# Attention values turned through DRAM, and a top-2 routed stage with its weight copy moved ahead and its expansion split 128 + 64

### Which function is being tuned?

```python
h = x + attention(rms_norm(x, norm1_w), w_qkv, w_out)     # 12 query heads, 3 key/value heads, 64 wide, rotary, causal
moe_in = rms_norm(h, norm2_w).reshape(B * S, HID)         # 1088 x 192
# moe_ffn, E = 16, TOPK = 2, FF = 384:
probs = jax.nn.softmax(x2d @ w_router, axis=-1)
vals, idx = jax.lax.top_k(probs, TOPK)                    # then normalised to sum 1 -> combine
for e in range(E):
    gate, up = jnp.split(x2d @ w_gate_up[e], 2, axis=-1)
    out = out + combine[:, e:e + 1] * ((jax.nn.silu(gate) * up) @ w_down[e])
...
# the last layer's ffn, 4 experts, the best one alone:
h = jax.nn.gelu(jnp.einsum('bte,neh->nbth', x, W1) + b1[:, None, None, :], approximate=False)
y = jnp.einsum('nbth,nhe->nbte', h, W2) + b2[:, None, None, :]
```

### What does the change do?

In the attention stage the values are projected with the tokens on partitions, written to DRAM per chunk and read back per head group as `vt`, with a row of zeros as padding; the 8 transposes of each group, their eviction on ScalarE and their places in the bank rotation go. In the last chunk the early router products stand between the steps of the weighing, no longer together.

In the top-2 stage the 192 features of an expansion are cut in 128 and 64 instead of 96 and 96. The weights' last 64 features lie on partitions 0 to 63 for the gate half and 64 to 127 for the up half, so the four last products (two halves of the tile, gate and up) each use 64 rows and 64 columns of the array. Rows are transposed as 128 and 64 features, the 64 a second time by a product onto the upper partitions. VectorE copies 1152 elements per partition of the second expert (before 1536, on 96 partitions) and 384 of the first. Three experts' weights are loaded at the start (before 7) and the other 13 after the first rows have come, with two experts in flight (before one). In both routed stages TensorE does the expansion of tile i + 2 at the end of turn i (before: of tile i + 1 at its start) and loads both expert numbers at the start of the turn; VectorE copies the weights before it multiplies the gate.

```diff
...
+            def write_values(c):
+                sp.wait_ge(taken, NT * (c + 1))
+                for u in range(2):
+                    sp.dma_start(v_rows[c, 128 * u:128 * (u + 1)], vtok[:, c % 2, u * D:(u + 1) * D]).then_inc(v_written, 16)
+                for m in range(2):
+                    sp.dma_start(v_rows[c, 256:CW, m * HD:(m + 1) * HD],
+                                 vtok[SLOT * (m + 1) - (CW - 256):SLOT * (m + 1), c % 2, 2 * D:2 * D + HD]).then_inc(v_written, 16)
+
+            def read_values(c):
+                sp.wait_ge(v_written, 64 * (c + 1))
+                if c >= 2:
+                    sp.wait_ge(filled, fill_of(GPC * (c - 1) - 1, 5) + 1)
+                for g in range(KVH):
+                    sp.dma_start(vt[SLOT * g:SLOT * g + N + 1, c % 2],
+                                 bass.AP(v_rows.tensor, c * (CW + 1) * D + g * WD, [[D, N + 1], [N * D, IC], [1, WD]])).then_inc(v_in[c % 2], 16)
...
+                    for u in range(2):
+                        for a in range(2):
+                            nc.tensor.matmul(to[:, u * D:(u + 1) * D], chunk(x2, c)[:, a, 128 * u:128 * (u + 1)], wv[:, a], start=a == 0, stop=a == 1)
+                    for a in range(2):
+                        for m in range(2):
+                            last = nc.tensor.matmul(to[SLOT * m:SLOT * (m + 1), 2 * D:2 * D + HD], chunk(x2, c)[:, a, CW - SLOT:CW],
+                                                    wv[:, a, m * HD:(m + 1) * HD], start=a == 0, stop=a == 1)
                 last.then_inc(projected, 1)
 
...
+                    if u == 4 and g % GPC == 0:
+                        pe.wait_ge(v_in[c % 2], 16 * KVH * (c // 2 + 1))
+                    to = bank(g, u)
                     for i in range(4):
                         for e in range(2):
-                            last = nc.tensor.matmul(to[e * WD:(e + 1) * WD, i * R:(i + 1) * R], vt[:, g % 2, 4 * j + i, :],
+                            last = nc.tensor.matmul(to[e * WD:(e + 1) * WD, i * R:(i + 1) * R], vt[:, c % 2, (g % GPC) * GI + 4 * j + i, :],
                                                     pt[:, g % 2, e, 4 * j + i, :], start=True, stop=True)
                 last.then_inc(filled, 1)
 
             def project_out(c, parts):
-                pe.wait_ge(moved, fill_of(GPC * c + GPC - 1, 6) + 1)
...
                     weigh(2 * c, u)
                     if more:
                         project(c + 1, 2 + u)
+                    elif u < ROUTED:
+                        env.route_early(pe, router, x2, 0, u, u + 1)
                 if not more:
-                    pe.wait_ge(router.small_in, 16)
                     pe.wait_ge(n2.ready, 2 * c)
-                    env.route_early(pe, router, x2, 0, 0, EARLY)
                 for u in range(6):
+                    if not more and ROUTED + u < EARLY:
+                        env.route_early(pe, router, x2, 0, ROUTED + u, ROUTED + u + 1)
                     weigh(2 * c + 1, u)
                     if more and 8 + u < NT:
                         project(c + 1, 8 + u)
                 project_out(c, (0,))
                 if more:
                     scores(2 * c + 2)
...
+    KU = [128 if top2 else HD + 1, HD]
+    REST, KT = D - 128, 128 if top2 else HD
     assert 2 * TL >= (T * K + E * (HT - 1)) // HT and TL >= 6
     END = (TL - 1) % 2
     with ExitStack() as ctx:
...
             room = [w[:].rearrange("p a t -> p (a t)") for w in env.whole]
-            up_copy = [r[0:HD, 0:2 * FN2].rearrange("p (a f) -> p a f", a=2) for r in room]
-            down_copy = [r[:, 2 * FN2:2 * FN2 + NH * D].rearrange("p (j d) -> p j d", d=D) for r in room]
+            UP = FN2 + BW
+            up_copy = [r[:, 0:UP] for r in room]
+            down_copy = [r[:, UP:UP + NH * D].rearrange("p (j d) -> p j d", d=D) for r in room]
+            low_copy = [r[:, UP + NH * D:UP + NH * D + BW] for r in room]
             tile_cmp = spare[0:1, K * NR * LISTS * TL:K * NR * LISTS * TL + 2 * TL * E].rearrange("p (i e) -> p i e", e=E)
             at_lane = experts.wd[:, E - 4:E].rearrange("p e j d -> p (e j d)").rearrange("p (k t r) -> p k t r", k=K, t=NR)
...
         def _(sp):
-            FIRST = 7
+            FIRST = 3 if load_experts else E
             if load_experts:
...
                 for p in range(2):
                     sp.wait_ge(x_in[p], 16)
-            for e in range(FIRST, E):
-                experts.load(sp, range(e, e + 1))
-                sp.wait_ge(w_in[e], experts.loaded)
-                sp.sem_inc(w_ready, 1)
+            for e in range(FIRST, E + 1):
+                if e < E:
+                    experts.load(sp, range(e, e + 1))
+                if e > FIRST:
+                    sp.wait_ge(w_in[e - 1], experts.loaded)
+                    sp.sem_inc(w_ready, 1)
             for p in range(2):
...
             def turn_x(i, p):
                 pe.wait_ge(x_in[p], i_half(i, p) * 16 + 16)
                 wait(pe, x_moved, i)
-                for a in range(2):
-                    last = nc.tensor.transpose(ps[0][0:HD, a * RT:(a + 1) * RT], xs[:, p, a * HD:(a + 1) * HD], env.ident)
+                if top2:
+                    nc.tensor.transpose(ps[0][:, 0:RT], xs[:, p, 0:128], env.ident)
+                    nc.tensor.transpose(ps[0][0:REST, RT:2 * RT], xs[:, p, 128:D], env.ident)
+                    last = nc.tensor.matmul(ps[0][REST:, RT:2 * RT], xs[:, p, 128:D], env.ident, start=True, stop=True)
+                else:
+                    for a in range(2):
+                        last = nc.tensor.transpose(ps[0][0:HD, a * RT:(a + 1) * RT], xs[:, p, a * HD:(a + 1) * HD], env.ident)
                 last.then_inc(x_turned, 1)
 
-            def expert(i):
-                return pe.value_load(tile_expert[0:1, bass.ds(i * 2, 1)], min_val=0, max_val=E - 1)
-
-            def up(i, p):
-                e = expert(i)
-                pe.wait_ge(w_ready, e + 1)
+            def expert(i, loaded=False):
+                e = pe.value_load(tile_expert[0:1, bass.ds(i * 2, 1)], min_val=0, max_val=E - 1)
+                if loaded:
+                    pe.wait_ge(w_ready, e + 1)
+                return e
+
+            def up(i, p, e):
                 pe.wait_ge(x_moved, i + 1)
                 pe.wait_ge(up_copied, i + 1)
-                for u in range(2):
-                    if top2:
-                        wait(pe, hid_ready if u else acted, i - 1)
-                    else:
-                        wait(pe, acted, i * 2 + (u - 3))
+                if top2:
+                    wait(pe, hid_ready, i - 1)
+                    for u in range(2):
+                        to, cut = ps[2 + 2 * p + u], slice(u * BW, (u + 1) * BW)
+                        nc.tensor.matmul(to[0:HT, 0:BW], xf[:, p, 0, 0:HT], wu[:, bass.ds(e, 1), cut].rearrange("p e f -> p (e f)"),
+                                         start=True, stop=False)
+                        nc.tensor.matmul(to[HT:RT, 0:BW], xf[:, p, 0, HT:RT], up_copy[p][:, cut], start=True, stop=False)
+                    for u in range(2):
+                        to, rest = ps[2 + 2 * p + u], slice(u * REST, (u + 1) * REST)
+                        nc.tensor.matmul(to[0:HT, 0:BW], xf[rest, p, 1, 0:HT], low_copy[p][rest], start=False, stop=True)
+                        nc.tensor.matmul(to[HT:RT, 0:BW], xf[rest, p, 1, HT:RT], up_copy[p][rest, FN2:], start=False, stop=True).then_inc(up_ready, 1)
+                for u in range(0 if top2 else 2):
+                    wait(pe, acted, i * 2 + (u - 3))
                     for a in range(2):
                         nc.tensor.matmul(ps[2 + 2 * p + u][0:HT, 0:BW], xf[0:KU[a], p, a, 0:HT],
                                          wu[0:KU[a], bass.ds(e, 1), a, u * BW:(u + 1) * BW].rearrange("p e f -> p (e f)"),
...
             turn_x(0, 0)
             turn_x(1, 1)
-            up(0, 0)
+            up(0, 0, expert(0, True))
+            up(1, 1, expert(1, True))
 
             def body(i, p, ahead):
-                if ahead >= 1:
-                    up(i + 1, 1 - p)
+                later = not isinstance(i, int) or i >= 1
+                e_down = expert(i - 1) if later else None
+                e_up = expert(i + 2, True) if ahead >= 2 else None
                 turn_hidden(i, p)
                 if ahead >= 2:
                     turn_x(i + 2, p)
-                if not isinstance(i, int) or i >= 1:
-                    down(i - 1, 1 - p)
+                if later:
+                    down(i - 1, 1 - p, e_down)
+                if ahead >= 2:
+                    up(i + 2, p, e_up)
 
             tiles_loop(pe, body)
-            down(TL - 1, END)
+            down(TL - 1, END, expert(TL - 1))
             if norm_out:
...
                 return dve.value_load(tile_expert[0:1, bass.ds(i * 2 + m, 1)], min_val=0, max_val=E - 1)
 
             def copy_up(i, p):
+                first = expert(i, 0) if top2 else None
                 e = expert(i, 1)
```

(108 more changed lines are left out.)

### What did one profiled run look like?

How to read it: one execution, slowest core, us unless ns; L and a number is a source line. 1 busy time by engine, 2 the same in 40 slices (tenths; PEclk the granted TensorE clock), 3 DMA queues, 4 the chain that set the end, 5 groups by cost and what they waited for, 6 DMA issues and landing times. The chain is left out here.

```text
span 850.9 us, 17292 instructions
## 1 busy us (share of the span) xinstructions
PE 782.4 (92%) x6291; PEld 529.9 (62%) x6292; DVE 450.2 (53%) x918; ACT 367.6 (43%) x790; POOL 180.4 (21%) x191
## 2 busy tenths in 40 slices
PE   6999889899998889999989879998999899998997
PEld 4666567677775534444448556765579577765564
DVE  5667577877753623334349676774011466744231
ACT  2376543554442033333425575443332355432553
POOL 0461113635500134444200002000000020001242
PEclk9999999999988999999999999999999999998999
DMA  9031100000003977411134001666000026502111
GB/s 317 6 42 22 22 2 2 1 1 2 1 2 86 256 187 189 106 37 37 29 94 107 2 1 17 147 139 148 0 1 2 0 41 153 135 2 97 44 45 36
DMA packets 79249, 54.29 MB, mean 64 GB/s; under 512 B 52967, under 2 KB 72713, under 8 KB 79181
## 3 DMA queue, kind: packets, MB, share of 16 engines
q1 hardware_dynamic: 71644, 41.26, 20.4%
q0 software_dynamic: 3520, 7.87, 3.3%
q10 hardware_dynamic: 4016, 4.23, 1.5%
HBM read 44.88 MB, written 8.46 MB: 63 GB/s over the span
## 5 line engine op out<-in xcount | busy, mean ns | idle before, releaser
L80 PE MATMUL banks<-con 128*128 128x512 f32 (+1 forms) x230 | 99.7, 547 | 2.9 <-DVEq L2292 1.4
L1989 PE MATMUL banks<-moe_wu,moe_xf 96*64 x200 | 69.5, 492 | 11.8 <-issue 8.3
L1992 PE MATMUL banks<-x,moe_xf 96*64 96x384 f32 x200 | 69.6, 492 | 0.0
L80 PEld LDWEIGHTS banks<-con 128*128 128x128 f32 x230 | 41.9, 197 | 30.2 <-issue 26.9
L155 ACT ACTIVATE ln_sq<-x 96x544 f32<-96x544 f32 x32 | 20.9, 655 | 85.7 <-DVE x L147 85.6
L1989 PEld LDWEIGHTS banks<-moe_wu,moe_xf 96*64 96x64 f32 x200 | 25.4, 136 | 46.2 <-issue 46.2
L2315 DVE TENSOR_TENSOR moe_hid<-banks,moe_gs 128x384 f32<-128x384 f32 x25 | 13.9, 558 | 71.5 <-PE banks L1992 68.6
L689 PE MATMUL banks<-x,a_wqkv 96*96 96x272 f32 x192 | 48.0, 395 | 0.0
L2164 POOL DMA_INDIRECT moe_xs<-moe_x_rows,moe_taken x25 | 29.2, 1169 | 78.0 <-PE banks L1972 56.6
L1217 DVE TENSOR_TENSOR a_kx<-a_k,con 96x1632 f32<-96x1632 f32 x21 | 38.7, 1850 | 7.9 <-ACT a_k L994 7.7
L165 PE MATMUL banks<-ln_sq,con 96*96 96x272 f32 x128 | 35.9, 403 | 4.0 <-ACT ln_sq L155 3.9
(11 more groups left out here) (426 smaller groups left out, 1880.5 us busy)
## 6 DMA issues: line engine op xcount, KB each, us to landing
moe_wu<-in_moe_up SPq DMA_DIRECT2D x16, 576.0 KB, 5.0
f_w<-in_f_e SPq DMA_DIRECT2D x10, 576.0 KB, 9.0
moe_wd<-in_moe_down SPq DMA_DIRECT2D x16, 288.0 KB, 5.7
patch_px<-in_patches SPq DMA_DIRECT2D x4, 768.0 KB, 11.5
a_vt<-a_v_rows SPq DMA_DIRECT2D x72, 36.0 KB
a_v_rows<-a_vtok SPq DMA_DIRECT2D x24, 96.0 KB, 2.0
f_wu<-in_f_up SPq DMA_DIRECT2D x4, 576.0 KB
f_wd<-in_f_down SPq DMA_DIRECT2D x4, 576.0 KB
```

The costliest lines, as they stand in the source:

```text
L80: self.nc.tensor.matmul(self.ps[bank][:, 0:width], self.ident, self.con[:, 0:width], start=True, stop=True)
L1989: nc.tensor.matmul(ps[2 + 2 * p + u][0:HT, 0:BW], xf[0:KU[a], p, a, 0:HT], wu[0:KU[a], bass.ds(e, 1), a, u * BW:(u + 1) * BW].rearrange("p ...
L1992: last = nc.tensor.matmul(ps[2 + 2 * p + u][HT:RT, 0:BW], xf[0:KU[a], p, a, HT:RT], up_copy[p][0:KU[a], a, u * BW:(u + 1) * BW], start=a = ...
```

### How long did it take before?

| | before |
|---|---|
| time, median of 3 runs | 855.83 us (851.4 to 861.41) |
| the profiled execution: its time, its span | 852.73 us, 850.9 us |
| PE busy | 782.4 us, 92% |
| PEld, DVE, ACT, POOL busy | 529.9, 450.2, 367.6, 180.4 us |
| top-2 routed loop, 300 to 421 us of the span: PE, DVE, ACT, POOL busy | 109.59, 44.40, 45.94, 47.40 us of 121 |
| end of the attention stage, 200 to 268 us: PE, DVE, ACT, POOL busy | 65.24, 37.44, 25.82, 17.89 us of 68 |
| granted TensorE clock over the span; in the routed loop | 0.986; 1.00 |

### What happened to the run time?

The edit saved 3.4% of the run time.

The changed kernel takes 827.89 us (median of 4 runs, 823.73 to 843.1) beside 854.4 us for the kernel before (851.4 to 861.41): a ratio of 0.9662 with a 95% interval of 0.9579 to 0.9746. One of the four runs, 843.1 us at a mean granted clock of 0.963, is left out of the ratio as disturbed. The profiled execution took 827.48 us, its span is 825.6 us.

The account below looks back on a forecast made before the run. It took the top-2 loop to be bound by a cycle of expansion, gate, weight copy and next expansion, not TensorE alone. 855.8 - 20 (top-2) - 5 (attention) - 1 (top-1), with a few microseconds lost to new waits: 832 us, range 821 to 844.

Parts of the forecast that it names:

- The weight copy binds the loop, and taking it off the path is worth 0.5 us a turn: Top-2 loop: the cycle expansion, gate, weight copy, next expansion binds; copying ahead of the gate and expanding earlier saves 0.5 us.
- The four products over 64 features share the array: Top-2 expansion: if the four 64-feature products share the array, they take 0.64 us beside 1.28 us for the 128 features.
- The split of the expansion in 128 and 64 features: Top-2 expansion: takes 1.92 us instead of 2.56; the third row product adds about 0.1 us.
- The second, smaller copy is hidden: Top-2 loop: the second, smaller weight copy is hidden on VectorE; no cost was counted for it.
- The attention stage gains 5 us, the eight groups of value transposes: Attention: eight groups of transposes, 0.61 us each on nearly full TensorE, go; softmax hides the values' way through DRAM; 5 us.
- The top-1 stage gains about 1 us, and a few microseconds go to new waits: Top-1 stage has little idle to win, perhaps 1 us; a few microseconds of the kernel's gain are lost to new waits.
- Three experts first cost nothing: Weight loading: three experts first should cost nothing; the others follow two in flight and are needed only every 5 us.

### Why was the prediction right in its sum, and where its terms were not?

The main cause of the 26.5 us (854.4 to 827.89) is the new order of the top-2 loop. Before, each turn ran through a cycle: the expansion of a tile, the gate on it, then the copy of the weights for the tile after, then the next expansion. Copying first and expanding a tile further ahead breaks it (the two were only measured together): with the order changed but the expansion still in 96 and 96 features the mean period fell from 5.05 to 4.40 us, 14 us over 22 turns, and TensorE no longer paused.

- **The weight copy binds the loop, and taking it off the path is worth 0.5 us a turn: right, somewhat small.** It measured 0.65 us. The period was read from a single early turn, 4.96 us; the mean is 5.05. With the old order put back beside the new split the kernel took 873.87 us and in the steady turns each expansion started 0.20 us after a copy's end.
- **The four products over 64 features share the array: right.** They start within 0.02 us. The Trainium skill, page "TensorE: Matmul & The Clock Gate", section "Part 3: Packing small matmuls", says that products at different tile positions run at the same time; the trace agrees, with eight records in 0.7 us (342.19 to about 342.9).
- **The split of the expansion in 128 and 64 features is therefore worth 0.64 us a turn, less 0.1 for the third product that it needs to transpose the rows: too large.** It measured 0.20 us (4.40 to 4.20). The expansion went from 2.58 us (eight slots) to 2.25, not 1.92: the products over 64 rows start 0.42 us after the last ones over 128, where a slot is 0.32, and the two column halves no longer start together (341.66 and 341.77 for the last pair); the row product runs into the contraction and puts its second half 0.26 us behind the first, and the contraction takes 1.15 us, 1.02 without it. The forecast's parts add up to 1.04 us a turn (0.5, 0.64, less 0.1), of which it took 0.9; measured were 0.85. That the loop's total came out as forecast, 20 us beside 20.2 from its first transpose to its last contraction, is partly luck: the order's larger share made up for some of the split's smaller one, and 1.5 us of the 20.2 lie outside the 22 turns.
- **The second, smaller copy is hidden: right only because of the new order.** Under the old order the extra register load and copy, and a silu that can't begin before the whole expansion ends, made the period 6.03 us.
- **The attention stage gains 5 us, the eight groups of value transposes: the sign was right, the size too small and the larger part of the cause left out.** The stage gained 8.1 us. The forecast looked at the values alone. With the transposes put back alone the stage lost 3.1 us, not 4.9. The larger part came from a piece of the change that the sum left out: the early router products of the last chunk, spread between other products. With those alone put together again TensorE's granted clock fell from 1.00 to 0.50 while they ran, stayed there for about 13 us, and that end of the stage took 6.7 us longer. Before the change it fell in the same place, within the same 24 products, and stood at 0.50 from about 249.6 to 259.8 us; half of that, an estimate of 5 us, and the values' 3.1 us make up the 8.1. The trace shows no product waiting for the values from DRAM. Of the transposes' 4.9 us some came back as waits: ahead of the weighing's products TensorE waited 2.2 us for ScalarE and VectorE in the changed kernel, 0.7 us with the transposes put back. The rest was not traced.
- **The top-1 stage gains about 1 us, and a few microseconds go to new waits: not seen as such.** The top-1 loop gained about 0.5 us. No wait of note came up in the top-2 loop; what was lost lay in two stretches of preparation whose products the change leaves alone. Ahead of the top-2 loop it was 0.9 us: the products that list the rows took 5.49 us, 4.58 before, at a lower granted clock (0.89 where the kernel before had 1.00). With the loading put back this stretch was no shorter, and why the clock falls there stays open. Ahead of the top-1 loop it was about 2.4 us, with a clock of 0.78 and 0.80 in windows where the kernel before had 1.00; that stretch took 20.3 us before and 20.8 to 23.6 us in the changed kernel and its variants. Just ahead of it stand two rows of 12 early router products each, from 732.02 and 734.71 us in the changed kernel and from 759.85 and 762.54 us in the kernel before, and in all seven traces the clock falls to 0.50 within 5 us of the second row's end; what spreading them would do was not tried. Another 1.4 us went in the layers between the two loops, which the change leaves alone.
- **Three experts first cost nothing: right.** With seven first, and one load in flight, the kernel took 829.09 us, 0.9621 of the kernel before beside the changed kernel's 0.9662, and the period was 4.19 us.

So the time fell where it was forecast (832 us, range 821 to 844) on a sum in which the order's term was too small, the split's and the values' terms were too large, and the router products' term was missing. That these errors nearly cancel is luck. Over the whole span the granted clock did not rise (0.985, before 0.986): the time at 0.50 that went from the attention stage came up again in the preparation of the two loops, which took 0.9 and 2.4 us longer; why it came up there stays open.

### What carries over to other kernels?

In a software-pipelined loop, write down the cycle from one start of the busiest engine's work to the next through the other engines, and look for links whose only reason to be there is program order: a copy that needs nothing of this turn belongs ahead of the operation that does. Do that before making the engine's work shorter; here the shorter work was worth 0.2 us a turn with the copy off the cycle and made the kernel slower with it on. When a diff moves small products about, look at the granted clock in the windows behind their old place: their place can be worth more than their own time.

### What did the runs show of the hardware?

TensorE can be busy by its records and still lose its clock: in the kernel before the 24 router products of 16 columns stood in a window with 3.76 of 4 us busy and a clock of 0.95, and in the next two windows it was 0.50. In the run with the products together the busy share was 4.00 of 4.00 in the window where it fell to 0.78. Spread among products of 102 columns, the same 24 left it at 1.00. The Trainium skill, page "TensorE: Matmul & The Clock Gate", section "HAM oscillation", tells of a clock that falls when TensorE idles between bursts; here the records show no such idling (from 247 us to the fall at about 249.6 TensorE is busy 1.00 of each us), and the measurement decides. The ends of these records are modelled, so they do not show how full the array itself was.

The products of the expansion follow each other every 0.32 us, but at two changes of shape the step was 0.42 us: the first products over 64 rows start at 342.19, 0.42 us after the last ones over 128 rows, and with the expansion in 96 and 96 features the hidden transposes start at 343.11, 0.42 us after the last pair of the expansion (342.69). Not every change of shape shows it: in that run the expansion starts 0.16 us after the last product of the contraction (344.67 to 344.83), which is the contraction's own step. Cutting the expansion in two shapes added one step of 0.42 us here.
